# A transformer block with soft mixture of experts: sums for the output bias moved into the last pair, the first expert's products reordered

## The chip, the cores and the metric

The kernel runs on one core of a Trainium2 chip. The metric is the device time in microseconds (us) of one execution. A core has five engines that work side by side, each through its own queue of instructions, and wait for each other by semaphores: TensorE (PE: matrix products into the banks of PSUM), VectorE (DVE), ScalarE (ACT), GpSimd (POOL) and SyncE (SP), which here only issues DMA transfers.

## The reference

512 tokens (8 images of 64) with 192 features each go through a patch embedding, an attention block within each image, and a feed-forward block with 32 experts, from which the time mostly comes. In float32:

```python
h = tok(x); h = h + attn(layernorm(h)); h = h + ffn(layernorm(h))
# ffn, with xn the normalized tokens and phin the normalized phi:
logits = einsum('bld,des->bles', xn, phin)            # 32 experts x 32 slots
d_w = softmax(logits, axis=-1)                        # over the slots of an expert
c_w = softmax(logits.reshape(b, l, E * S), axis=-1)   # over all 1024 slots
slots = einsum('bld,bles->besd', xn, d_w)
h1 = gelu(einsum('besd,edh->besh', slots, w1) + b1)   # 192 -> 768
eo = einsum('besh,ehd->besd', h1, w2) + b2            # 768 -> 192
out = einsum('bkd,blk->bld', eo.reshape(b, E * S, d), c_w)
```

## The kernel before

The feed-forward block keeps the accuracy of float32 by splitting each operand into a high part (rounded) and a low part (the rest): high times high, high times low and low times high are summed. ScalarE makes the high parts of the weights (`w1h`, `w2s`) and copies results out of PSUM, VectorE makes the low parts (`w1l`, `w2s`, `hl`) and half of the high parts of the hidden layer (`hh`), GpSimd scales the softmax weights.

**Loops.** The 32 experts run in 8 groups of four, and a group in two pairs, `u = 0` and `u = 1`. The first two groups and the last one (`first`, `last`) are written out, the others are a hardware loop. Each engine has a `body` that lists its work for a group; the order in these lists is the order in its queue, and everything else is held by semaphores.

**TensorE.** For a pair, `f1_pair` makes the first layer of both experts (`full_rows` over the first 128 features, `half_rows` over the other 64; six hidden tiles, two in a bank). Then `f2` makes the second layer: for each expert two halves of the rows, `r = 0` and `r = 1`, each with its own bank. A half is six times two products, the high one (L1071, 384 columns) and the low one (L1072, 192 columns). One tile `t` of the hidden layer is ready after ScalarE's gelu (`gelu_bank`), the high part (`h_hi`, or `h_hi1` for tiles 2 and 3, which ScalarE makes at L425) and the low part (`h_lo`, VectorE's L594, two tiles each).

**Banks of the second layer** (`f2_bank_of`, L213): banks 0, 1 and then 2, 0 in the first pair of a group, banks 3, 4 and then again 3, 4 in the second. Where a bank comes back, the product waits with `eo_add` until VectorE has added high and low part of the earlier half (`eot`, L790) from it; before that ScalarE has copied the low part out (`eol`, L531).

**The bias of the second layer** isn't added to each expert. `totals` (VectorE, L754) works out from the softmax sums how much weight each expert has for each token (`uR`, then `ru`, the reciprocal of the whole sum); it signals `gate_up`. `sum_transposes` (TensorE, L1099) turns `uR`, ScalarE copies it to `gateT` (L551), and `output_bias` (L1115) multiplies it with the biases at the very end, between the combination of group 6 and that of group 7. `combine` (L1087) sums the experts' outputs, which DMA has turned around into `eog` (the last group: `phi_in_rows`). The last part waits for the transfer of expert 31.

**Start.** Before the first expert TensorE runs `FILL` products of ones (`keep_busy`, L956). The slots of the first expert come first out of PSUM (`slots_hi_first`, L440 on ScalarE, then `slots_lo_first`, L618 on VectorE), those of experts 1 to 3 afterwards. ScalarE loads the gelu table just before the first gelu.

Of the kernel before, what the change touches and what calls it, by code (L numbers as in the profile page):

```python
# [11 lines left out]
F32 = mybir.dt.float32  # L12
# [18 lines left out]
L2_EPS2 = 1e-24  # L31
WARM_UP = 11
PIECES = 6
FILL = 5
POOL_TILE = 2
SB = S // 2
D1 = D + 1
# [12 lines left out]
def vit_block(nc, xT, wtokT, wattnA, wattnC, phi, b2, wts, out):  # L50
# [3 lines left out]
    with ctx:  # L54
# [155 lines left out]

            return R[:, 3 * (u ^ second) + k, :]

        def f2_bank_of(u, second, r):  # L213

            return R[:, ((0, 1), (2, 0))[second][r] if u == 0 else 3 + r, :]

        def images(x, par):

# [154 lines left out]
        def _(act):  # L373
# [146 lines left out]
            def body(j, first, last):  # L520
                for u in range(2):
                    a, i = j * EG + 2 * u, 2 * u
                    more = not (last and u == 1)
                    grp, nxt = j + u, (2 * u + 2) % EG

                    def low_copy(second, r):

                        e = a + second
                        act.wait_ge(f2_bank, e * 2 + (r + 1))
                        wait(act, eo_add, e * 2 + (r - 1))  # L530
                        nc.scalar.activation(eol[:, r, :], f2_bank_of(u, second, r)[:, D:2 * D],  # L531
                                             ACT.Copy).then_inc(eo_cp, 1)

                    gelu(a, 0, i, j)
                    gelu(a + 1, 1, i + 1, j)
                    if more:
                        w1_split(a + 2, 0, nxt, grp)
                    low_copy(0, 0)
                    if u == 1:
                        act.wait_ge(cwT_mm, j + 1)  # L540
                        if not last:
                            wait(act, comb, j)
                        nc.scalar.activation(cwT_last if last else cwT[:, :], R[:, G, :], ACT.Copy).then_inc(cwT_up, 1)
                    if more:
                        w1_split(a + 3, 1, nxt + 1, grp)
                    low_copy(0, 1)
                    if u == 1 and not last:
                        slots_hi(j + 1)
                    if last and u == 0:
                        act.wait_ge(gT_mm, 1)  # L550
                        nc.scalar.activation(gateT[:, :], R[0:3 * E, 4, :], ACT.Copy).then_inc(gT_up, 1)  # L551
                    if more:
                        w2_split(a + 2, 0, nxt, grp)
                    low_copy(1, 0)
                    low_copy(1, 1)
                    if more:
                        w2_split(a + 3, 1, nxt + 1, grp)
# [4 lines left out]
        def _(dve):  # L562
# [213 lines left out]
            def body(j, first, last):  # L776
                for u in range(2):
                    a, i = j * EG + 2 * u, 2 * u
                    more = not (last and u == 1)
                    grp, nxt = j + u, (2 * u + 2) % EG  # L780

                    def add_low(second, r):

                        e = a + second
                        dve.wait_ge(eo_cp, e * 2 + (r + 1))
                        if u == 1:
                            dve.wait_ge(eo_in[second], j * EO_IN + EO_IN)
                        elif not first:
                            dve.wait_ge(eo_in[2 + second], j * EO_IN)
                        nc.vector.tensor_tensor(eot[:, 2 * second + r, :], f2_bank_of(u, second, r)[:, 0:D], eol[:, r, :],  # L790
                                                ALU.add).then_inc(eo_add, 1)

                    h_split(a, 0)
                    h_split(a + 1, 1)
                    if u == 0 and last:
                        totals()
                    if first and u == 0:
                        dve.wait_ge(w1_lo, 2)
                        dve.wait_ge(w2_lo, 2)
                    if more:  # L800
                        w1_split(a + 2, 0, nxt, grp)
                    add_low(0, 0)
                    if more:
# [25 lines left out]
        def _(pe):  # L829
# [166 lines left out]
            def f1_pair(a, j, u, first_group, last_group):  # L996
# [7 lines left out]
                def full_rows(second):  # L1004

                    slot = 2 * u + second
                    for t in range(HT):
# [5 lines left out]
                        if second and t % 2:  # L1013
                            y.then_inc(f1_bank, 1)

                def half_rows(second):

                    slot = 2 * u + second
# [18 lines left out]
                if first:  # L1037
                    pe.wait_ge(far_cp, 2 * NT - 1)
                if u == 0:
                    pe.wait_ge(sl_lo, 2 if first else j * 4 + 4 + MORE)  # L1040
                elif last_group:
                    pe.wait_ge(gT_up, 1)
                full_rows(0)
                if first:
                    pe.wait_ge(sl_lo, 4)
                half_rows(0)
# [9 lines left out]
                    combine(j - 1, False)  # L1056
                full_rows(1)

            def f2(e, u, second, r):

                par = second
                bank = f2_bank_of(u, second, r)
                if r == 0:
                    pe.wait_ge(w2_lo, e + 1)
                if second and not (u == 0 and r == 0):
                    pe.wait_ge(eo_add, e * 2 - (1 if u == 0 or r == 0 else 0))
                for t in range(HT):
                    if r == 0 and t % 2 == 0:
                        pe.wait_ge(h_lo, e * 3 + (t // 2 + 1))
                    rows = slice(P * r, P * r + P)  # L1070
                    mm(bank[:, 0:2 * D], hh[:, par, t, rows], w2s[:, par, t, :], start=(t == 0), stop=False)  # L1071
                    x = mm(bank[:, 0:D], hl[:, par, t, rows], w2s[:, par, t, 0:D], start=False, stop=(t == HT - 1))  # L1072
                x.then_inc(f2_bank, 1)

            def combine(j, last):

# [17 lines left out]
            def sum_transposes():  # L1094

                pe.wait_ge(gate_up, 1)
                pe.wait_ge(gelu_bank, (NG - 1) * 12 + 6)
                for t in range(NT):
                    x = nc.tensor.transpose(R[0:3 * E, 4, P * t:P * t + P], uR[:, t, :].bitcast(F32), ident[:, :])  # L1099
                x.then_inc(gT_mm, 1)  # L1100

            def weight_transposes(j):
# [15 lines left out]
            def body(j, first, last):  # L1118
                for u in range(2):
                    a = j * EG + 2 * u  # L1120
                    f1_pair(a, j, u, first, last)
                    f2(a, u, 0, 0)
                    if u == 1:
                        weight_transposes(j)
                    f2(a, u, 0, 1)
                    if u == 1 and not last:
                        slots(j + 1)
                    f2(a + 1, u, 1, 0)
                    if u == 0 and last:
                        sum_transposes()  # L1130
                    f2(a + 1, u, 1, 1)

            groups(pe, body, 2)
            combine(NG - 2, False)
# [50 lines left out]
```

## Time and profile before

| what | value |
|---|---|
| median of 3 runs | 305.63 us (305.3 to 305.95) |
| the profiled execution: its time | 305.52 us |
| its span, first to last instruction | 303.7 us |
| TensorE busy | 295.3 us (97%) |
| VectorE busy | 247.7 us (82%) |
| ScalarE busy | 221.3 us (73%) |
| GpSimd busy | 74.8 us (25%) |
| mean granted TensorE clock | 0.997 of full speed |

The span leaves out 1.82 us of the profiled execution's time (305.52 less 303.7), which lie before the first and behind the last instruction. A busy share tells how full an engine was, not whether its idle time mattered: that is read from the timelines around the idle time. Ends of matrix products are modelled and overlap with the next, so the start of the next one is what counts; the distance of two starts is called a step here.

### The profile page before, as it was taken

Reading aid. Unit: us, or ns where it says so; the run is one execution under the profiler, and the core shown is the slowest. Engines: PE = TensorE matmul, PEld = TensorE weight load, DVE = VectorE, ACT = ScalarE, POOL = GpSimd, SP = SyncE. Lnnn points to the kernel's source line nnn. Section 1 sums busy time; section 2 is a strip of 40 time slices with the busy share of each in tenths; the row PEclk is TensorE's granted clock in tenths of the full one; section 3 lists DMA queues with packets and bytes.
Section 4 is the critical chain, followed back from the end, with each engine's and each line's share of the span. In section 5 each row is a group of like instructions: output and inputs, shape, how many; then the busy total and the mean of one; then the engine's idle time right before and its main releaser. Section 6 shows DMA issues by size and latency. Waiting matters only on the chain.

```text
span 303.7 us, 7603 instructions
## 1 busy us (share of the span) xinstructions
PE 295.3 (97%) x2604; PEld 279.1 (92%) x2604; DVE 247.7 (82%) x437; ACT 221.3 (73%) x486; POOL 74.8 (25%) x111
## 2 busy tenths in 40 slices
PE   7999999999999999999999999999999999998995
PEld 7998678899999999999999999999999999998993
DVE  0568998989798979887988889897979797969751
ACT  1379689969686969586968696878688767877740
POOL 1274568035003500340033202230124003500000
PEclk9999999999999999999999999999999999999998
DMA  7992000828180847076616653474438352910112
GB/s 252 376 411 78 0 2 0 311 65 317 43 312 8 278 136 293 20 231 186 237 74 182 233 189 122 128 266 149 183 71 319 108 230 57 325 35 12 41 41 65
DMA packets 20430, 48.50 MB, mean 160 GB/s; under 512 B 2266, under 2 KB 11452, under 8 KB 20412
## 3 DMA queue, kind: packets, MB, share of 16 engines
q1 hardware_dynamic: 20412, 48.26, 46.4%
q8 instruction: 11, 0.18, 0.3%
q14 instruction: 7, 0.06, 0.1%
HBM read 41.56 MB, written 0.39 MB: 138 GB/s over the span
## 4 chain that ended last, share of the span: by engine, by line
PE 83%; DVE 7%; ACT 6%; DMA 2%; issue 1%; SPq 0%; DVEq 0%; ACTq 0%
PE R L1071 24%; PE R L1010 22%; PE R L1026 11%; PE R L1072 11%; PE R L969 5%; PE Y L1087 4%; PE R L860 3%; DMA pe_exp<-xT_dram 2%; ACT hf L418 1%; PE R L1107 1%; DVE mE L683 1%; DVE hl L594 1%; DVE pe_exp L691 1%; ACT w2s L405 1%; ACT pe_exp L502 1%
## 5 line engine op out<-in xcount | busy, mean ns | idle before, releaser
L1071 PE MATMUL R<-w2s,hh 128*128 128x384 f32 x384 | 112.8, 362 | 1.5 <-DVE eot L790 1.2
L418 ACT ACTIVATE hf<-R,raw 128x256 f32<-128x256 f32 x192 | 73.8, 495 | 31.6 <-PE R L1026 25.8
L1072 PE MATMUL R<-w2s,hl 128*128 128x192 f32 x384 | 96.1, 250 | 0.0
L1071 PEld LDWEIGHTS R<-w2s,hh 128*128 128x128 f32 x384 | 72.2, 188 | 3.1 <-DVE eot L790 1.7
L1072 PEld LDWEIGHTS R<-w2s,hl 128*128 128x128 f32 x384 | 73.4, 191 | 0.0
L594 DVE TENSOR_TENSOR hl<-hf,hh 128x512 fp32r<-128x512 f32 x96 | 64.3, 698 | 3.3
L1010 PE MATMUL R<-xABh,w1h 128*128 128x256 f32 x192 | 56.4, 294 | 0.0
L1010 PE MATMUL R<-xABl,w1h 128*128 128x256 f32 x192 | 54.2, 282 | 0.0
L1010 PE MATMUL R<-xABh,w1l 128*128 128x256 f32 x192 | 54.2, 282 | 0.0
L316 POOL TENSOR_TENSOR dwn<-pe_exp,rE 128x128 f32 (+1 forms) x32 | 20.0, 649 | 127.0 <-DVE rE L717 125.4
L591 DVE CAST hh<-hf 128x512 fp32r<-128x512 f32 x64 | 28.7, 449 | 22.8 <-ACT hf L418 22.6
L581 DVE TENSOR_TENSOR w2s<-raw,w2s 128x1152 fp32r<-128x1152 f32 x30 | 40.2, 1339 | 3.9 <-ACT w2s L405 3.8
L576 DVE TENSOR_TENSOR w1l<-raw,w1h 128x1152 fp32r<-128x1152 f32 x30 | 41.9, 1396 | 0.0
L316 POOL TENSOR_TENSOR cws<-pe_exp,tE 128x128 f32 (+1 forms) x32 | 30.1, 968 | 38.8 <-PE R L1107 38.8
L1010 PEld LDWEIGHTS R<-xABh,w1h 128*128 128x128 f32 x192 | 36.5, 190 | 3.0 <-issue 1.7
L400 ACT ACTIVATE w1h<-raw 128x1152 fp32r<-128x1152 f32 x32 | 39.1, 1223 | 0.0
L531 ACT ACTIVATE eol<-R 128x192 f32<-128x192 f32 x64 | 23.7, 370 | 20.8 <-PE R L1072 20.8
L405 ACT ACTIVATE w2s<-raw 128x1152 fp32r<-128x1152 f32 x32 | 38.2, 1193 | 0.0
L1010 PEld LDWEIGHTS R<-xABl,w1h 128*128 128x128 f32 x192 | 36.7, 191 | 0.0
L1010 PEld LDWEIGHTS R<-xABh,w1l 128*128 128x128 f32 x192 | 36.6, 191 | 0.0
L1026 PE MATMUL R<-xCh,w1h 64*128 64x256 f32 x192 | 28.9, 297 | 0.5 <-issue 0.5
L1026 PE MATMUL R<-xCl,w1h 64*128 64x256 f32 x192 | 27.2, 279 | 0.0
(187 smaller groups left out, 436.0 us busy)
## 6 DMA issues: line engine op xcount, KB each, us to landing
raw<-wts_dram SPq DMA_DIRECT2D x32, 579.0 KB, 5.3
raw<-wts_dram SPq DMA_DIRECT2D x32, 576.0 KB, 4.0
eog<-eot SPq DMA_DIRECT2D x56, 96.0 KB, 3.3
pe_exp<-xT_dram SPq DMA_DIRECT2D x4, 384.0 KB, 6.1
phi_in_rows<-phi_dram SPq DMA_DIRECT2D x1, 768.5 KB, 7.6
phi_in_rows<-eot SPq DMA_DIRECT2D x8, 96.0 KB, 2.8
eog<-wtokT_dram SPq DMA_DIRECT2D x1, 672.0 KB, 4.8
wat<-wattnA_dram SPq DMA_DIRECT2D x1, 193.0 KB
```

Of the source, the lines that this page charges most:

```text
L316: return nc.gpsimd.tensor_tensor(dst[:, t, :].rearrange("p (e s) -> p e s", s=S), pe_exp[:, t, bass.ds(j * GC, GC)].rearrange("p (e s) -> ...
L400: nc.scalar.activation(w1h[:, par, :], raw[:, slot, 0:W1], ACT.Copy).then_inc(w1_hi, 1)
L405: nc.scalar.activation(w2s[:, par, :, 0:D], raw[:, slot, W1:W1 + W2].rearrange("p (t d) -> p t d", t=HT), ACT.Copy).then_inc(w2_hi, 1)
L418: g = nc.scalar.activation(hf[:, at:at + ROWS], f1_bank_of(slot // 2, par, k)[:, m * ROWS:(m + 1) * ROWS], ACT.Gelu, bias=raw[:, slot, W1 ...
L576: nc.vector.tensor_tensor(w1l[:, par, :], raw[:, slot, 0:W1], w1h[:, par, :].bitcast(F32), ALU.subtract).then_inc(w1_lo, 1)
L581: nc.vector.tensor_tensor(w2s[:, par, :, D:2 * D], raw[:, slot, W1:W1 + W2].rearrange("p (t d) -> p t d", t=HT), w2s[:, par, :, 0:D].bitca ...
L591: nc.vector.tensor_copy(hh[:, par, 2 * k:2 * k + 2, :], hidden(par, k)).then_inc(h_hi, 1)
L594: nc.vector.tensor_tensor(hl[:, par, 2 * k:2 * k + 2, :], hidden(par, k), hh[:, par, 2 * k:2 * k + 2, :].bitcast(F32), ALU.subtract).then_ ...
L1010: y = mm(tile_of(second, t), w[:, second, c], x[:, slot, :], start=(not second and p == 0 and t % 2 == 0), stop=(second == 1 and p == 2), ...
L1026: y = mm(tile_of(second, t), w[rows, second, c], x[rows, slot, :], start=(second == 1 and p == 0 and t in BANK_FIRST), stop=(second == 0 a ...
L1071: mm(bank[:, 0:2 * D], hh[:, par, t, rows], w2s[:, par, t, :], start=(t == 0), stop=False)
L1072: x = mm(bank[:, 0:D], hl[:, par, t, rows], w2s[:, par, t, 0:D], start=False, stop=(t == HT - 1))
```

## The change

Four edits are made. In what follows expert numbers count from 0, so the last group has experts 28 to 31, and its last pair is 30 and 31.

1. `totals` (VectorE), `sum_transposes` (TensorE) and the copy to `gateT` (ScalarE) move from the first pair of the last group to its last pair. The transposes go to bank 2 instead of 4. The wait for `gT_up` ahead of the last pair's first layer goes.
2. The second layer of expert 31 goes to banks 0 and 1 instead of 3 and 4 (`last` in `f2_bank_of`), and doesn't wait for `eo_add` any more.
3. `full_rows` of the first expert becomes `first_rows`: 12 products with the slots' high part first, which wait for `sl_hi` instead of `sl_lo`, then the 6 with the low part. `FILL` goes from 5 to 3.
4. The second layer of the first expert becomes `f2_first`: tiles 0 and 1 for both banks, then the high products of tiles 2 and 3 for both banks, then their low ones, then tiles 4 and 5.

```diff
-FILL = 5
+FILL = 3
+SUM_BANK = 2
...
+        def f2_bank_of(u, second, r, last=False):
+
+            if u == 0:
+                return R[:, ((0, 1), (2, 0))[second][r], :]
+            return R[:, r if last and second else 3 + r, :]
...
-                    if last and u == 0:
-                        act.wait_ge(gT_mm, 1)
-                        nc.scalar.activation(gateT[:, :], R[0:3 * E, 4, :], ACT.Copy).then_inc(gT_up, 1)
                     if more:
                         w2_split(a + 2, 0, nxt, grp)
                     low_copy(1, 0)
+                    if last and u == 1:
+                        act.wait_ge(gT_mm, 1)
+                        nc.scalar.activation(gateT[:, :], R[0:3 * E, SUM_BANK, :], ACT.Copy).then_inc(gT_up, 1)
                     low_copy(1, 1)
...
                     h_split(a, 0)
                     h_split(a + 1, 1)
-                    if u == 0 and last:
+                    if u == 1 and last:
                         totals()
...
+                def first_rows():
+
+                    for high in (True, False):
+                        if not high:
+                            pe.wait_ge(sl_lo, 2)
+                        for t in range(HT):
+                            c = slice(P * t, P * t + P)
+                            for w, x in ((w1h, xABh), (w1l, xABh)) if high else ((w1h, xABl),):
+                                mm(tile_of(0, t), w[:, 0, c], x[:, 0, :], start=(high and w is w1h and t % 2 == 0),
+                                   stop=False, skip_group_check=True)
...
                 if u == 0:
-                    pe.wait_ge(sl_lo, 2 if first else j * 4 + 4 + MORE)
-                elif last_group:
-                    pe.wait_ge(gT_up, 1)
-                full_rows(0)
+                    pe.wait_ge(*((sl_hi, 2) if first else (sl_lo, j * 4 + 4 + MORE)))
+                first_rows() if first else full_rows(0)
...
-                if second and not (u == 0 and r == 0):
+                if second and not (r == 0 if u == 0 else last):
                     pe.wait_ge(eo_add, e * 2 - (1 if u == 0 or r == 0 else 0))
...
+            def f2_first():
+
+                pe.wait_ge(w2_lo, 1)
...
+                pe.wait_ge(h_lo, 1)
+                for r in range(2):
+                    pe.wait_ge(gelu_bank, r + 1)
+                    for t in (0, 1):
+                        step(t, r, True, True)
+                pe.wait_ge(h_hi1, 1)
+                for r in range(2):
+                    for t in (2, 3):
+                        step(t, r, True, False)
+                pe.wait_ge(h_lo, 2)
+                for r in range(2):
+                    for t in (2, 3):
+                        step(t, r, False, True)
+                pe.wait_ge(h_lo, 3)
+                for r in range(2):
+                    for t in (4, 5):
+                        x = step(t, r, True, True)
+                    x.then_inc(f2_bank, 1)
...
             def sum_transposes():

                 pe.wait_ge(gate_up, 1)
-                pe.wait_ge(gelu_bank, (NG - 1) * 12 + 6)
+                pe.wait_ge(gelu_bank, NG * 12)
                 for t in range(NT):
-                    x = nc.tensor.transpose(R[0:3 * E, 4, P * t:P * t + P], uR[:, t, :].bitcast(F32), ident[:, :])
+                    x = nc.tensor.transpose(R[0:3 * E, SUM_BANK, P * t:P * t + P], uR[:, t, :].bitcast(F32), ident[:, :])
...
-                    if u == 0 and last:
+                    if u == 1 and last:
                         sum_transposes()
```

**TensorE, last group.** The queue before, between the two halves of expert 29's second layer (first pair of the last group; `uR` are the experts' weights, L1071 and L1072 the high and the low product):

```order
L1071 MATMUL R<-w2s,hh 128x384
L1072 MATMUL R<-w2s,hl 128x192
L1099 MATMUL R<-ident,uR 96x128 [waits gelu_bank,gate_up]
L1099 MATMUL R<-ident,uR 96x128 x3
L1071 MATMUL R<-w2s,hh 128x384 [waits eo_add]
L1072 MATMUL R<-w2s,hl 128x192
L1071 MATMUL R<-w2s,hh 128x384
L1072 MATMUL R<-w2s,hl 128x192
```

The same place of the changed kernel (its L1083 and L1084 are L1071 and L1072 of before):

```order
L1083 MATMUL R<-w2s,hh 128x384
L1084 MATMUL R<-w2s,hl 128x192
L1083 MATMUL R<-w2s,hh 128x384 [waits eo_add]
L1084 MATMUL R<-w2s,hl 128x192
L1083 MATMUL R<-w2s,hh 128x384
```

And the changed kernel's queue between the two halves of expert 31's second layer, in the last pair:

```order
L1083 MATMUL R<-w2s,hh 128x384
L1084 MATMUL R<-w2s,hl 128x192
L1143 MATMUL R<-ident,uR 96x128 [waits gelu_bank,gate_up]
L1143 MATMUL R<-ident,uR 96x128 x3
L1083 MATMUL R<-w2s,hh 128x384
L1084 MATMUL R<-w2s,hl 128x192
```

The four transposes have gone from ahead of the product that waits for `eo_add` in the first pair, and stand one pair later, ahead of a product that waits for nothing.

**VectorE, last group.** The queue before, behind the split of expert 29's hidden layer (L758 to L765 is `totals`, L576 the low part of expert 30's first weights, L790 the first sum of expert 28):

```order
L594 TENSOR_TENSOR hl<-hf,hh 128x512 [waits h_hi]
L758 CAST b2r<-b2s 96x192 [waits b2_in,tE_up]
L759 TENSOR_TENSOR b2r<-b2s,b2r 32x192 [waits dve_link]
L760 TENSOR_TENSOR uE<-sE,tE 128x128
L761 CAST uR<-uE 128x4x32 [waits dve_link]
L762 TENSOR_TENSOR uR<-uE,uR 128x4x32 [waits dve_link]
L763 CAST uR<-uE 128x4x32
L764 TENSOR_REDUCE uS<-uE 128x4
L765 RECIPROCAL ru<-uS 128x4 [waits dve_link]
L576 TENSOR_TENSOR w1l<-raw,w1h 128x1152 [waits w1_hi]
L790 TENSOR_TENSOR eot<-R,eol 128x192 [waits eo_in2,eo_cp]
```

The changed kernel's queue behind the split of expert 31's hidden layer (its L793 are the sums of expert 30):

```order
L597 TENSOR_TENSOR hl<-hf,hh 128x512 [waits h_hi]
L761 CAST b2r<-b2s 96x192 [waits b2_in,tE_up]
L762 TENSOR_TENSOR b2r<-b2s,b2r 32x192 [waits dve_link]
L763 TENSOR_TENSOR uE<-sE,tE 128x128
L764 CAST uR<-uE 128x4x32 [waits dve_link]
L765 TENSOR_TENSOR uR<-uE,uR 128x4x32 [waits dve_link]
L766 CAST uR<-uE 128x4x32
L767 TENSOR_REDUCE uS<-uE 128x4
L768 RECIPROCAL ru<-uS 128x4 [waits dve_link]
L793 TENSOR_TENSOR eot<-R,eol 128x192 [waits eo_in0,eo_cp] x2
```

The eight instructions of `totals` are now ahead of expert 30's sums instead of ahead of expert 30's weights and expert 28's sums.

**TensorE, first pair.** The queue before, at the start of the first expert's second layer (first bank, six tiles):

```order
L1071 MATMUL R<-w2s,hh 128x384 [waits h_lo,w2_lo]
L1072 MATMUL R<-w2s,hl 128x192
L1071 MATMUL R<-w2s,hh 128x384
L1072 MATMUL R<-w2s,hl 128x192
L1071 MATMUL R<-w2s,hh 128x384 [waits h_lo]
L1072 MATMUL R<-w2s,hl 128x192
L1071 MATMUL R<-w2s,hh 128x384
L1072 MATMUL R<-w2s,hl 128x192
L1071 MATMUL R<-w2s,hh 128x384 [waits h_lo]
L1072 MATMUL R<-w2s,hl 128x192
L1071 MATMUL R<-w2s,hh 128x384
L1072 MATMUL R<-w2s,hl 128x192
```

The changed kernel (L1095 is the high product, L1097 the low one; `gelu_bank` and `h_hi1` are the waits that `f2_first` adds):

```order
L1095 MATMUL R<-w2s,hh 128x384 [waits gelu_bank,h_lo,w2_lo]
L1097 MATMUL R<-w2s,hl 128x192
L1095 MATMUL R<-w2s,hh 128x384
L1097 MATMUL R<-w2s,hl 128x192
L1095 MATMUL R<-w2s,hh 128x384 [waits gelu_bank]
L1097 MATMUL R<-w2s,hl 128x192
L1095 MATMUL R<-w2s,hh 128x384
L1097 MATMUL R<-w2s,hl 128x192
L1095 MATMUL R<-w2s,hh 128x384 [waits h_hi1]
L1095 MATMUL R<-w2s,hh 128x384 x3
L1097 MATMUL R<-w2s,hl 128x192 [waits h_lo]
L1097 MATMUL R<-w2s,hl 128x192 x3
```

The two banks now take turns, so that eight products in place of four lie ahead of the first that needs tiles 2 and 3, and the high ones of these no longer wait for the low part. The number of products is the same.

## Rows read from the trace of the kernel before

**Rows 1.** The page: chain that ended last, by engine; clock in 40 slices.

```profile
PEclk9999999999999999999999999999999999999998
...
PE 83%; DVE 7%; ACT 6%; DMA 2%; issue 1%; SPq 0%; DVEq 0%; ACTq 0%
```

**Rows 2.** TensorE's timeline, last group, first pair: start us, us, instruction, idle before.

```profile
277.51 0.60 PE L1099 MATMUL R<-ident,uR 128*96 128x128 f32 x4
...
279.32 0.44 PE L1071 MATMUL R<-w2s,hh 128*128 128x384 f32 x1 [1.22 <-DVE eot L790]
...
281.12 0.30 PE L1010 MATMUL R<-xABh,w1h 128*128 128x256 f32 x1
```

**Rows 3.** VectorE's timeline, last group: totals and the sums around them.

```profile
275.69 0.25 DVE L758 CAST b2r<-b2s 96x192 fp32r<-96x192 f32 x1
...
277.13 0.22 DVE L763 CAST uR<-uE 128x128 fp32r<-128x128 f32 x1
...
277.67 1.33 DVE L576 TENSOR_TENSOR w1l<-raw,w1h 128x1152 fp32r<-128x1152 f32 x1
...
278.92 0.35 DVE L790 TENSOR_TENSOR eot<-R,eol 128x192 f32<-128x192 f32 x1
...
291.24 0.35 DVE L790 TENSOR_TENSOR eot<-R,eol 128x192 f32<-128x192 f32 x1
```

**Rows 4.** TensorE's timeline, group 6, same place: second half and next first layer.

```profile
246.15 0.36 PE L1071 MATMUL R<-w2s,hh 128*128 128x384 f32 x1
...
247.85 0.30 PE L1010 MATMUL R<-xABh,w1h 128*128 128x256 f32 x1
```

**Rows 5.** TensorE's timeline, last group, last pair and the closing combination.

```profile
289.66 0.60 PE L1107 MATMUL R<-ident,cws 128*128 128x128 f32 x4
...
290.36 0.36 PE L1071 MATMUL R<-w2s,hh 128*128 128x384 f32 x1
...
293.21 0.36 PE L1071 MATMUL R<-w2s,hh 128*128 128x384 f32 x1
...
297.36 0.87 PE L1087 MATMUL Y<-phi_in_rows,xT 96*64 96x192 f32 x8
```

**Rows 6.** ScalarE's timeline, last group: copy of the sums, a low-part copy.

```profile
278.15 0.59 ACT L551 ACTIVATE gateT<-R 96x512 fp32r<-96x512 f32 x1 [1.15 <-PE R L1099]
...
293.69 0.33 ACT L531 ACTIVATE eol<-R 128x192 f32<-128x192 f32 x1 [1.38 <-PE R L1072]
```

**Rows 7.** DMA issues from 285 us on: KB each, median us to landing.

```profile
phi_in_rows<-eot SPq DMA_DIRECT2D x4, 96.0 KB, 2.8
```

**Rows 8.** TensorE's timeline, first pair of the first group.

```profile
44.69 1.38 PE L956 MATMUL R<-ones 128*128 128x128 f32 x10
...
45.83 0.36 PE L1010 MATMUL R<-xABh,w1h 128*128 128x256 f32 x1
...
49.94 0.38 PE L1026 MATMUL R<-xCh,w1h 64*128 64x256 f32 x2 [0.46 <-issue]
...
53.46 0.34 PE L1071 MATMUL R<-w2s,hh 128*128 128x384 f32 x1
...
54.47 0.44 PE L1071 MATMUL R<-w2s,hh 128*128 128x384 f32 x1 [0.30 <-DVE hl L594]
...
59.32 0.44 PE L1071 MATMUL R<-w2s,hh 128*128 128x384 f32 x1
```

**Rows 9.** ScalarE's and VectorE's timelines, same stretch.

```profile
50.87 2.30 ACT L418 ACTIVATE hf<-R,raw 128x256 f32<-128x256 f32 x6
...
53.03 0.66 ACT L425 ACTIVATE hh<-hf 128x512 fp32r<-128x512 f32 x1
...
48.83 1.01 DVE L618 TENSOR_TENSOR xCl<-R,xCh 128x384 fp32r<-128x384 f32 x2
...
57.64 1.35 DVE L576 TENSOR_TENSOR w1l<-raw,w1h 128x1152 fp32r<-128x1152 f32 x1
...
58.91 0.35 DVE L790 TENSOR_TENSOR eot<-R,eol 128x192 f32<-128x192 f32 x1
```

More of the change, by code:

```diff
@@ L211, in f1_bank_of @@
             return R[:, 3 * (u ^ second) + k, :]
-        def f2_bank_of(u, second, r):
-            return R[:, ((0, 1), (2, 0))[second][r] if u == 0 else 3 + r, :]
+        def f2_bank_of(u, second, r, last=False):
+            if u == 0:
+                return R[:, ((0, 1), (2, 0))[second][r], :]
+            return R[:, r if last and second else 3 + r, :]
         def images(x, par):
@@ L530, in low_copy @@
                         wait(act, eo_add, e * 2 + (r - 1))
-                        nc.scalar.activation(eol[:, r, :], f2_bank_of(u, second, r)[:, D:2 * D],
+                        nc.scalar.activation(eol[:, r, :], f2_bank_of(u, second, r, last)[:, D:2 * D],
                                              ACT.Copy).then_inc(eo_cp, 1)
@@ L789, in add_low @@
                             dve.wait_ge(eo_in[2 + second], j * EO_IN)
-                        nc.vector.tensor_tensor(eot[:, 2 * second + r, :], f2_bank_of(u, second, r)[:, 0:D], eol[:, r, :],
-                                                ALU.add).then_inc(eo_add, 1)
+                        nc.vector.tensor_tensor(eot[:, 2 * second + r, :], f2_bank_of(u, second, r, last)[:, 0:D],
+                                                eol[:, r, :], ALU.add).then_inc(eo_add, 1)
                     h_split(a, 0)
                     h_split(a + 1, 1)
-                    if u == 0 and last:
+                    if u == 1 and last:
                         totals()
@@ L1057, in f1_pair, with f2 @@
                 full_rows(1)
-            def f2(e, u, second, r):
+            def f2(e, u, second, r, last=False):
                 par = second
-                bank = f2_bank_of(u, second, r)
+                bank = f2_bank_of(u, second, r, last)
                 if r == 0:
                     pe.wait_ge(w2_lo, e + 1)
-                if second and not (u == 0 and r == 0):
+                if second and not (r == 0 if u == 0 else last):
                     pe.wait_ge(eo_add, e * 2 - (1 if u == 0 or r == 0 else 0))
@@ L1073, in f2, with step @@
                 x.then_inc(f2_bank, 1)
+            def f2_first():
+                pe.wait_ge(w2_lo, 1)
+                def step(t, r, high, low):
+                    bank = f2_bank_of(0, 0, r)
+                    rows = slice(P * r, P * r + P)
+                    if high:
+                        x = mm(bank[:, 0:2 * D], hh[:, 0, t, rows], w2s[:, 0, t, :], start=(t == 0), stop=False)
+                    if low:
+                        x = mm(bank[:, 0:D], hl[:, 0, t, rows], w2s[:, 0, t, 0:D], start=False, stop=(t == HT - 1))
+                    return x
+                pe.wait_ge(h_lo, 1)
[16 more added lines that the diff above has]
+                    x.then_inc(f2_bank, 1)
             def combine(j, last):
@@ L1121, in body @@
                     f1_pair(a, j, u, first, last)
[L1122 to L1125, printed above, removed]
+                    if first and u == 0:
+                        f2_first()
+                    else:
+                        f2(a, u, 0, 0)
+                        if u == 1:
+                            weight_transposes(j)
+                        f2(a, u, 0, 1)
                     if u == 1 and not last:
                         slots(j + 1)
-                    f2(a + 1, u, 1, 0)
-                    if u == 0 and last:
+                    f2(a + 1, u, 1, 0, last)
+                    if u == 1 and last:
                         sum_transposes()
-                    f2(a + 1, u, 1, 1)
+                    f2(a + 1, u, 1, 1, last)
             groups(pe, body, 2)
```

## Prediction

> **What bounds the kernel now.** The page comes first. TensorE was busy 97% of the span, the chain that ended last runs over it for 83%, and its clock is full in every slice but the very last [rows 1]. So time can be won only where TensorE stands still or does something needless. A list of waits then shows for TensorE in the expert groups next to nothing between the first group and the last one: the change touches the only two places with gaps. I read those in the timelines of the engines on both sides.
>
> The gap in the last group is plain. The four transposes of the sums start at 277.51, and the next product only at 279.32, after 1.22 us of idle that the first sum of expert 28 (`eot`) ended [rows 2]. VectorE shows why that sum is late: it spends 275.69 to 277.67, 1.98 us, on `totals`, and the low part of a weight and the sum come behind it, at 277.67 and 278.92 [rows 3]. In group 6, without `totals`, the same half runs right through: 1.70 us from its first product at 246.15 to the next first layer at 247.85 [rows 4]; in the last group the same stretch, behind the idle time, took 281.12 − 279.32 = 1.80 [rows 2].
>
> The gaps in the first pair are smaller: 0.46 us of idle before 49.94 and 0.30 before 54.47 [rows 8]. At 59.32 a third product starts right after VectorE's first sum, which ends at 58.91 + 0.35 = 59.26 [rows 8, 9]. That last one decides what gaps ahead of it are worth.
>
> **Edit 1, what it gives.** `totals` gone from the first pair, expert 28's sum ends 1.98 us earlier: 278.92 + 0.35 − 1.98 = 277.29 [rows 3]. TensorE, without the transposes, comes to the product that wants it at 277.51 [rows 2]. So it starts there, with 0.22 us to spare, and 279.32 − 277.51 = 1.81 us go. The half behind it takes 1.70 instead of 1.80, as in group 6 [rows 2, 4]. The last pair starts **1.91 us** earlier, at 279.21. VectorE and ScalarE follow TensorE in that pair, so I shift their times by 1.91 too.
>
> **Edit 1, what it costs in the last pair.** TensorE has four transposes more. The same number of transposes of `cws` stands in this pair already: from 289.66 to the next product at 290.36 are 0.70 us, where a step of a high and a low product takes 1.70 / 6 = 0.28 [rows 4, 5]. So four cost **0.42 us**. They come where the second half of expert 31 started, at 293.21 − 1.91 = 291.30 [rows 5].
>
> Do they wait? `gate_up` needs the first six instructions of `totals`, 277.13 + 0.22 − 275.69 = 1.66 us, and these begin where VectorE began expert 30's first sum: 291.24 + 1.66 − 1.91 = 290.99 [rows 3]. 0.31 us to spare. Expert 30's first sum then ends at 291.24 + 1.98 + 0.35 − 1.91 = 291.66. Behind it are its second sum, about 0.3 later, ScalarE's low copy of expert 31, due at 293.69 − 1.91 = 291.78 [rows 6], and a transfer that lands 2.8 us later [rows 7], near 294.8, when the closing combination wants it at 297.36 − 1.49 = 295.87 [rows 5]. ScalarE's copy of the sums, 0.59 us [rows 6], comes behind that low copy, from about 292.1 to 292.7, while TensorE still runs the last half (291.30 + 0.42 + 1.70 = 293.42). If this cover were gone it would cost up to its 0.59. All four are hidden, two of them by little.
>
> **Edit 2** is worth nothing against before, but edit 1 needs it. TensorE reaches expert 31's first half at 293.21 − 1.70 − 1.91 = 289.60 [rows 4, 5]. In bank 3 it would have to wait for expert 30's sum until 291.66, 2.06 us, and the gain would be gone. In bank 0 it waits for nothing.
>
> **Edits 3 and 4.** Ten records of the five filling products take 45.83 − 44.69 = 1.14 us [rows 8], so three take 0.68, and the first layer may start at 45.37, 0.46 earlier. But expert 1's part at 49.94 wants a low part of the slots that VectorE makes from 48.83 to 49.84 [rows 8, 9], and nothing of the change is ahead of that in VectorE's queue. The 0.46 become idle time at 49.94. The second layer starts at 53.46 as before [rows 8]. There `f2_first` puts eight products ahead of the high part of tiles 2 and 3, which ScalarE ends at 53.03 + 0.66 = 53.69 [rows 9]; four steps are 1.13 us, so TensorE comes there at 54.59 and doesn't wait. Two steps from 53.46 lead to 54.03, and before, the third began at 54.47: 0.44 us are saved, with a slow restart like the 0.10 above, 0.54. But twelve steps and six of the next expert lead from 53.46 to 58.56, and there the product wants the sum that ends at 59.26. This sum stands behind a weight's low part (57.64), behind the splits of both hidden layers, which follow ScalarE's gelus from 50.87 on [rows 9]; ScalarE starts these after it has loaded their table, and not when TensorE lets it. So the 0.54 also turns into a wait, of 0.76 us in place of 0.2. **Sum: 0.** What before doesn't show is four low products in a row: between nothing extra and a whole step each instead of a third, 4 × 0.19 = 0.76, which is just the slack. I take 0, as one low product alone already fits into a third of a step.
>
> **Sum.** −1.81 − 0.10 + 0.42 = −1.49 us. The profiled execution took 305.52, so 304.03; the median of 305.63 gives 304.14. I say 304.1, 0.5% less.
>
> **The rivals.** *The clock drops, and it gets slower.* TensorE now stands still more in a small place: about 0.9 us before 49.94 and 0.76 before 59.32. If the clock fell to the lower of its two levels (1.2 instead of 2.4 GHz) there, each us of work would take two. It decides once the work done at half speed passes 1.49 + 0.61 = 2.10 us; the whole second layer of the pair at half speed, four halves of 1.70, would cost 6.8 and give 310.8. Against it: the idle 1.22 us in the last group and both gaps in the first left the clock full [rows 1, 2, 8]. The Trainium skill has this rival ("TensorE: Matmul & The Clock Gate", section "A second HAM failure mode: psum-queue depth-cycling"): a kernel that went through its PSUM banks in turn, with short pauses between the groups of products, swung between half and full clock. By that rule `f2_first`, which takes its two banks in turn, would lose; the trace speaks against it so far.
>
> *The slacks in the last group don't hold.* `gate_up` has 0.31, the sum of expert 28 has 0.22. If either comes late by as much as the margin again, 0.2 to 0.4 are lost; with both, and ScalarE's 0.59 uncovered, up to 1.2. Time 304.3 to 305.3, likeliest 304.5. For it: a chain of small dependent instructions on VectorE, read from one execution. Against it: I shifted rows of the same instructions.
>
> *The first pair gives its gain after all.* If VectorE's sum at 58.91 came earlier, for instance since its inputs were late through TensorE, up to 0.54 more: 303.6. Against it: the chain behind ScalarE's table load.
>
> *The change does nothing.* If another wait held the product at 279.32 as long as the sum did, 305.6. ScalarE's and VectorE's queues show none.
>
> **How the numbers follow.** Forecast 0.78 (303.8 to 304.4); slacks 0.10; first pair 0.06; nothing 0.03; clock 0.03. A measurement of this kernel can tell 0.2%, 0.61 us, from no change. Faster: 0.78 + 0.06 and most of the 0.10, 0.92. Same: the rest of it and the nothing, 0.05. Slower: 0.03. The range goes from 303.5 (first pair, and some spread) to 304.9 (slacks).
>
> **What the profile of the changed kernel should show.** No idle time before expert 29's second half; a last pair that starts 1.9 us earlier; four transposes in it without idle time ahead; expert 31's first half without a wait; TensorE's idle time in the first pair grown to 0.9 at expert 1's part and to 0.7 or so ahead of expert 1's second half, none in between, and VectorE's first sum at 58.9 as before. I am wrong if that sum moves, if TensorE waits for `gate_up`, or if the closing combination waits longer than before for expert 31's transfer.

## The result, and the profile after

The changed kernel takes 303.88 us (median of 5 runs, 303.55 to 303.97); beside it before took 305.31. The ratio is 0.9947, with a 95% interval from 0.9936 to 0.9958: 0.5% faster (the two medians alone give 0.9953, 1.43 us). The profiled execution took 303.95 us, its span is 302.2 us, against 303.7 before.

I read the profile after in the order of the steps. TensorE's timeline in the last group, first pair, at the second half of expert 29's second layer (start us, us, instruction):

```profile
277.31 0.25 PE L1084 MATMUL R<-w2s,hl 128*128 128x192 f32 x1
277.40 0.36 PE L1083 MATMUL R<-w2s,hh 128*128 128x384 f32 x1
...
279.11 0.30 PE L1013 MATMUL R<-xABh,w1h 128*128 128x256 f32 x1
```

The product that stood idle for 1.22 us [rows 2] now follows its predecessor at 277.40, one low product's step of 0.09 behind, and 1.71 us later the last pair begins: 279.11 instead of 281.12. VectorE's timeline of the last group shows where `totals` went:

```profile
275.59 1.35 DVE L579 TENSOR_TENSOR w1l<-raw,w1h 128x1152 fp32r<-128x1152 f32 x1
276.85 0.35 DVE L793 TENSOR_TENSOR eot<-R,eol 128x192 f32<-128x192 f32 x1
...
289.24 0.25 DVE L761 CAST b2r<-b2s 96x192 fp32r<-96x192 f32 x1
...
290.68 0.22 DVE L766 CAST uR<-uE 128x128 fp32r<-128x128 f32 x1
...
291.23 0.61 DVE L793 TENSOR_TENSOR eot<-R,eol 128x192 f32<-128x192 f32 x2
292.05 0.36 DVE L793 TENSOR_TENSOR eot<-R,eol 128x192 f32<-128x192 f32 x1 [0.21 <-ACT eol L534]
```

The low part of expert 30's weights starts right at 275.59, expert 28's sum ends at 276.85 + 0.35 = 277.20, and `totals` fills 289.24 to 291.23. `gate_up` is given at 290.68 + 0.22 = 290.90. The last pair on TensorE and the closing combination:

```profile
287.65 0.60 PE L1151 MATMUL R<-ident,cws 128*128 128x128 f32 x4
...
288.36 0.36 PE L1083 MATMUL R<-w2s,hh 128*128 128x384 f32 x1
...
289.78 0.36 PE L1083 MATMUL R<-w2s,hh 128*128 128x384 f32 x1
...
291.49 0.60 PE L1143 MATMUL R<-ident,uR 128*96 128x128 f32 x4
291.84 0.42 PE L1083 MATMUL R<-w2s,hh 128*128 128x384 f32 x1
...
293.70 1.52 PE L1131 MATMUL Y<-eog,cwT 128*64 128x192 f32 x16
...
295.77 2.44 PE L1131 MATMUL Y<-phi_in_rows,xT 96*64 96x192 f32 x24
```

The transposes of the sums (L1143) start at 291.49 without idle time ahead, 0.59 after `gate_up`. Expert 31's first half starts at 289.78, 1.8 us before expert 30's first sum is there (291.23 + 0.35 = 291.58), since its banks are free. ScalarE's timeline has the copy of the sums in a gap:

```profile
291.69 0.33 ACT L534 ACTIVATE eol<-R 128x192 f32<-128x192 f32 x1 [1.38 <-PE R L1084]
292.12 0.59 ACT L557 ACTIVATE gateT<-R 96x512 fp32r<-96x512 f32 x1
293.81 0.33 ACT L534 ACTIVATE eol<-R 128x192 f32<-128x192 f32 x1 [1.09 <-PE R L1084]
```

Then the first pair. TensorE's timeline there:

```profile
44.60 0.94 PE L959 MATMUL R<-ones 128*128 128x128 f32 x6
45.29 0.36 PE L1027 MATMUL R<-xABh,w1h 128*128 128x256 f32 x1
...
49.85 0.39 PE L1040 MATMUL R<-xCh,w1h 64*128 64x256 f32 x2 [0.92 <-issue]
...
53.36 0.34 PE L1095 MATMUL R<-w2s,hh 128*128 128x384 f32 x1
...
54.48 0.88 PE L1095 MATMUL R<-w2s,hh 128*128 128x384 f32 x4
55.20 0.58 PE L1097 MATMUL R<-w2s,hl 128*128 128x192 f32 x4
...
59.22 0.44 PE L1083 MATMUL R<-w2s,hh 128*128 128x384 f32 x1 [0.54 <-DVE eot L793]
```

and VectorE's, the two instructions that TensorE waits for:

```profile
48.74 1.01 DVE L621 TENSOR_TENSOR xCl<-R,xCh 128x384 fp32r<-128x384 f32 x2
...
58.82 0.35 DVE L793 TENSOR_TENSOR eot<-R,eol 128x192 f32<-128x192 f32 x1
```

The first layer starts at 45.29 instead of 45.83; 0.09 of these 0.54 us are scatter (this profile runs 0.09 ahead of the one before, as the next paragraph shows), and the rest comes back as idle time: 0.92 us before 49.85, where it was 0.46 [rows 8]. `f2_first` runs from 53.36 without a pause, and before 59.22 there are 0.54 of idle time where there was next to none. As a step, the distance to the high product ahead of it, this is 0.99 us instead of 0.29: a wait of 0.70, where 0.76 was forecast. The sum that this product waits for starts at 58.82; before it was 58.91 [rows 9].

**Reading two profiles against each other.** The time of an execution scatters by some tenths ahead of the experts, where the inputs arrive. VectorE's low part of the slots, at 48.83 before and at 48.74 after, is a mark behind that scatter: nothing of the change is ahead of it. In the profiles of this study it lies anywhere from 48.30 to 49.16. Differences from this mark on are sharper than differences of times:

| kernel | mark | mark to first layer of expert 2 | from there to the `cws` transposes of the last group | on to the first closing product | on to the last group's combination | mark to end of span |
|---|---|---|---|---|---|---|
| before | 48.83 | 12.28 | 228.55 | 5.63 | 2.07 | 254.87 |
| the full change | 48.74 | 12.27 | 226.64 | 6.05 | 2.07 | 253.46 |

So the first pair gave 0.01 us, the last group's first pair 1.91, and the transposes took 0.42 back: 1.50. Behind the start of the last combination the full change's profile is 0.09 longer, which leaves 254.87 − 253.46 = 1.41. The wait for expert 31's transfer isn't the cause: inside this combination TensorE's weight loads stand idle for it for 0.39 us in the kernel before and for 0.40 us in the changed one:

```profile
298.92 1.17 PEld L1087 LDWEIGHTS Y<-phi_in_rows,xT 32*64 32x64 f32 x16 [0.39 <-DMA phi_in_rows<-eot]
```

```profile
297.34 1.17 PEld L1131 LDWEIGHTS Y<-phi_in_rows,xT 32*64 32x64 f32 x16 [0.40 <-DMA phi_in_rows<-eot]
```

### The profile page after: what moved, and what is told of

It is laid out like the page before. It is cut to its first block, busy times and chain, and to the rows that moved or that the text cites. A ratio compares the mean times of both kernels' runs of the same rounds, so it can differ in the third digit from the quotient of the medians.

```text
span 302.2 us, 7595 instructions
## 1 busy us (share of the span) xinstructions
PE 295.0 (98%) x2600; PEld 279.5 (92%) x2600; DVE 247.5 (82%) x437; ACT 221.3 (73%) x486; POOL 74.8 (25%) x111
## 4 chain that ended last, share of the span: by engine, by line
PE 82%; DVE 7%; ACT 5%; DMA 3%; SPq 1%; issue 1%; DVEq 0%
PE R L1083 24%; PE R L1013 22%; PE R L1040 12%; PE R L1084 11%; PE R L972 5%; PE Y L1131 3%; DMA pe_exp<-xT_dram 2%; PE R L863 1%; PE R L1151 1%; DVE hl L597 1%; DVE mE L686 1%; DMA phi_in_rows<-eot 1%; DVE pe_exp L694 1%; ACT w2s L408 1%; ACT hf L421 1%
## 5 line engine op out<-in xcount | busy, mean ns | idle before, releaser
L1083 PE MATMUL R<-w2s,hh 128*128 128x384 f32 x372 | 109.2, 362 | 0.5 <-DVE eot L793 0.5
L1084 PE MATMUL R<-w2s,hl 128*128 128x192 f32 x372 | 93.1, 250 | 0.0
L1083 PEld LDWEIGHTS R<-w2s,hh 128*128 128x128 f32 x372 | 69.9, 188 | 1.6 <-DVE eot L793 0.8
L1084 PEld LDWEIGHTS R<-w2s,hl 128*128 128x128 f32 x372 | 71.1, 191 | 0.0
L1013 PE MATMUL R<-xABh,w1h 128*128 128x256 f32 x186 | 54.6, 293 | 0.0
L1013 PE MATMUL R<-xABl,w1h 128*128 128x256 f32 x186 | 52.5, 282 | 0.0
L1013 PE MATMUL R<-xABh,w1l 128*128 128x256 f32 x186 | 52.5, 282 | 0.0
L1013 PEld LDWEIGHTS R<-xABh,w1h 128*128 128x128 f32 x186 | 35.3, 190 | 3.0 <-issue 1.7
L1013 PEld LDWEIGHTS R<-xABl,w1h 128*128 128x128 f32 x186 | 35.5, 191 | 0.0
L1013 PEld LDWEIGHTS R<-xABh,w1l 128*128 128x128 f32 x186 | 35.5, 191 | 0.0
```

What stands on the lines that cost most here:

```text
L1013: y = mm(tile_of(second, t), w[:, second, c], x[:, slot, :], start=(not second and p == 0 and t % 2 == 0), stop=(second == 1 and p == 2), ...
```

## Experiments

Each kernel is told against before, which ran beside it on the same chip (medians 305.43 to 305.56 in the three series), and by its profile from the mark on. The full change ran a second time as a base:

> The full change once more, beside the others of this series. 1.4 to 1.5 below before, as the first time; it is the base for the next three.

Measured: 303.94 us, ratio 0.9951 (0.9937 to 0.9965), 253.45 us from the mark on; it repeats.

### One half of the change at a time

**Only the last group.** The full change with the first pair of before:

```diff
-FILL = 3
+FILL = 5
...
-                    pe.wait_ge(*((sl_hi, 2) if first else (sl_lo, j * 4 + 4 + MORE)))
-                first_rows() if first else full_rows(0)
+                    pe.wait_ge(sl_lo, 2 if first else j * 4 + 4 + MORE)
+                full_rows(0)
...
-                    if first and u == 0:
-                        f2_first()
-                    else:
-                        f2(a, u, 0, 0)
...
```

> The kernel before with the edits in the last group alone (totals, transposes and copy in the last pair, expert 31 in banks 0 and 1); the first pair is that of before. By my sum all of the gain is here: minus 1.49 us against before, so about 303.8 to 303.9, and the same as the full change within 0.2. If the first pair carried a part of the gain, this kernel would be up to 0.5 slower than the full change.

Measured: 304.28 us, ratio 0.9958 (0.9944 to 0.9973). The interval holds the full change's 0.9947. From the mark to the end of the span are 253.50 us, 0.04 more than with the full change. The median is 0.4 above the 303.8 to 303.9 that I expected, and the ratio 0.0007 to 0.0011 above those of the two runs of the full change, 0.2 to 0.3 us, which the intervals can't tell from nothing. Within that, the gain is all here.

**Only the first pair.** The full change with `totals`, the transposes, the copy, the wait for `gT_up` and the banks of expert 31 as before:

> The kernel before with the edits in the first pair alone (3 filling products, high products first, the second layer bank by bank); the last group is that of before. By my sum 0: TensorE comes 0.5 us earlier to a product that waits for VectorE's first sum, and waits longer. About 305.3. If the gain reached the end it would be 304.8; if pauses in the first pair brought the clock down, above 306.

Measured: 305.51 us, ratio 1.0 (0.9991 to 1.0009), 254.89 from the mark on, where before has 254.87. Its list of waits has both waits for VectorE's sums, the lengthened one and the one in the last group (engine, line, what it waited for: us in total, times, longest):

```profile
PE R L1085 <- DVE eot L793: 1.8, 2, 1.2
...
PE R L1040 <- issue: 0.9, 1, 0.9
```

1.8 us are 0.54 in the first pair and 1.2 in the last group, and 0.9 is the idle time before expert 1's part. The first pair moves no time at all.

### What the first pair's order is worth without the wait

If the order really saves 0.5 us that a wait takes back, it must show where the wait is gone. Expert 1's second half waits because bank 0 comes back too early. In the first group the two banks `Y`, which sum up the output later, are still free:

```diff
-        def f2_bank_of(u, second, r, last=False):
+        def f2_bank_of(u, second, r, last=False, start=False):

+            if start and u == 0 and second and r:
+                return Y[:, 1, :]
             if u == 0:
...
-                if second and not (r == 0 if u == 0 else last):
+                if second and not (r == 0 or start if u == 0 else last):
                     pe.wait_ge(eo_add, e * 2 - (1 if u == 0 or r == 0 else 0))
```

(`start` is true in the first group.) With the full change:

> The full change, and in the first pair of the first group expert 1's second half goes to a bank that nothing else uses there (one of the two that sum the output later), so that it doesn't wait for VectorE's first sum. The trace of the changed kernel has a step of 0.99 us at this wait (58.23 to 59.22) where an unheld one has 0.29, and 0.08 of slow restart: 0.78 less if TensorE alone sets the pace from there on, about 303.1. If VectorE, which is not faster by this, holds TensorE at one of its next waits, part or all of it comes back: 303.1 to 303.9.

Measured: **303.36 us, ratio 0.9928 (0.9912 to 0.9945)**, the fastest kernel of this study. TensorE's timeline at the place where it waited:

```profile
58.55 0.37 PE L1085 MATMUL R<-w2s,hh 128*128 128x384 f32 x1
...
58.84 0.36 PE L1085 MATMUL Y<-w2s,hh 128*128 128x384 f32 x1
...
60.58 0.30 PE L1015 MATMUL R<-xABh,w1h 128*128 128x256 f32 x1
```

The product into `Y` comes 0.29 after the high product ahead of it: no wait. From the mark to the first layer of expert 2 are 60.58 − 49.06 = 11.52 us instead of 12.27, so 0.75 are won, and 252.64 to the end instead of 253.46: they stay won. VectorE's sum is where it was, 10.07 behind the mark, and TensorE doesn't meet it again later. The same edit on the kernel before:

> The kernel before, and expert 1's second half in the first pair goes to a bank that nothing else uses there, so that it doesn't wait for VectorE's first sum. In the trace of before this wait costs 0.19 in the step and 0.08 of restart: 0.27 less than before. The full change gained 0.8 by the same edit; the difference, 0.5, is what the first pair's new order saves and hands over to the wait. If this kernel gains 0.8 as well, the new order is worth nothing even without the wait.

Measured: 305.12 us, ratio 0.9988 (0.9979 to 0.9997). From the mark to the first layer of expert 2 are 12.02 us, 0.26 less than before. 0.75 less 0.26 is 0.49: that is what the new order gives, and what the full change hands over to the wait.

### Are the other banks of expert 31 needed?

```diff
-            return R[:, r if last and second else 3 + r, :]
+            return R[:, 3 + r, :]
...
-                if second and not (r == 0 if u == 0 else last):
+                if second and not (u == 0 and r == 0):
```

> The full change, but expert 31's second layer is back in banks 3 and 4, with its waits for expert 30's sums. In the trace of the changed kernel TensorE starts expert 31's first half at 289.78, and expert 30's first sum ends at 291.58, so it should wait 1.8 us, with 0.1 for the restart: about 1.9 slower than the full change, 305.8, which is slower than before. If the other banks are of no use, the time stays at 303.9.

Measured: 306.29 us, ratio 1.0035 (1.002 to 1.0051), so slower than before; the 2.4 over the full change are more than the 1.9 expected. The ten executions fall into two clusters: six from 306.08 to 306.34, four from 307.16 to 307.72. The profiled one is of the upper cluster, and 256.98 from the mark on are 3.5 more than the full change has. Its timeline of TensorE:

```profile
291.32 0.41 PE L1083 MATMUL R<-w2s,hh 128*128 128x384 f32 x1 [1.73 <-issue]
...
291.66 0.36 PE L1083 MATMUL R<-w2s,hh 128*128 128x384 f32 x1
...
291.96 0.58 PE L1083 MATMUL R<-w2s,hh 128*128 128x384 f32 x1
...
294.11 1.05 PE L1143 MATMUL R<-ident,uR 128*96 128x128 f32 x4
...
295.39 0.36 PE L1083 MATMUL R<-w2s,hh 128*128 128x384 f32 x1
```

The idle time is the expected one, 1.73 us. But from 291.96 on a high product takes 0.58 instead of 0.36. The windows of this stretch name the reason (busy us and count of each engine, then the granted clock as a share of full speed, the share of DMA, GB/s):

```profile
289.60:291.30 1.70, 0.00 (x0) 0.01 (x1) 1.60 (x8) 0.33 (x1) 0.00 (x0) 1.00 0.00 0
...
292.00:293.00 1.00, 1.00 (x6) 1.00 (x5) 0.00 (x0) 0.00 (x0) 0.00 (x0) 0.50 0.38 97
293.00:294.00 1.00, 1.00 (x6) 1.00 (x5) 0.00 (x0) 0.00 (x0) 0.00 (x0) 0.50 0.39 100
294.00:295.00 1.00, 1.00 (x7) 0.97 (x6) 0.29 (x1) 0.33 (x1) 0.00 (x0) 0.50 0.00 0
295.00:296.00 1.00, 1.00 (x8) 1.00 (x8) 0.06 (x1) 0.59 (x1) 0.00 (x0) 0.84 0.00 0
```

The granted clock is 0.50, the lower of the two levels (1.2 GHz), from about 292 to 295.3. Behind the idle time TensorE started at the full clock, lost it 0.6 us later, and has it again at 295.39. I had counted the clock as a rival for the first pair; here it is, in a place where the change avoids it.

**Is it the idle time?** The same kernel again, and beside it one whose TensorE runs products of ones in place of the idle time, into the bank that the sums use later (`last` is passed on for the last pair alone, so that they run only there):

```diff
+                if last and second and r == 0:
+                    pe.wait_ge(gelu_bank, NG * 12)
+                    for _ in range(7):
+                        mm(R[:, SUM_BANK, 0:P], ones[:, :], ones[:, :], start=True, stop=True)
```

> The full change with expert 31 back in banks 3 and 4, once more, beside the next kernel. Two clusters again if the clock falls in some executions behind the 1.73 us of idle time: about 0.6 above before, and others 1.4 above that.

Measured: 306.72 us, ratio 1.0043 (1.0025 to 1.0061). Of twelve executions six lie from 305.74 to 306.44 with a mean clock of 0.996 or more, six from 307.01 to 308.33 with 0.990 to 0.994. The same split as the first time.

> The same kernel, but TensorE runs seven products of ones (0.23 us each, 1.6 in all) in place of most of its 1.73 us of idle time; the product behind them still waits for expert 30's sum. If the slow cluster comes from the clock falling behind idle time, it is gone: all executions at about 0.6 above before, and a clock of 1.00 in this stretch. If it comes from something else (the transfers, VectorE), it stays.

Measured: 305.8 us, ratio 1.0012 (1.0004 to 1.0021). All eleven executions lie from 305.43 to 306.61, with a mean clock of 0.996 or more; none is in the upper cluster. The window of the filled stretch:

```profile
289.60:291.30 1.70, 1.70 (x16) 1.70 (x15) 1.58 (x8) 0.33 (x1) 0.00 (x0) 1.00 0.00 0
292.00:294.00 2.00, 1.93 (x13) 1.93 (x14) 0.28 (x2) 0.00 (x0) 0.00 (x0) 1.00 0.23 57
```

TensorE did no more useful work than in the kernel with the old banks, and the long executions are gone. It was the idle time. At 305.8 the filled kernel is the 1.9 over the full change that the wait alone should cost. The lower clusters of the unfilled one, with medians of 306.2 and 306.1, lie 0.3 to 0.4 above it; both profiles of that kernel are of the upper cluster, so what these 0.3 to 0.4 us are isn't shown.

### How much room is behind totals

VectorE gets instructions ahead of `totals` whose result isn't used, n = 1, 3 and 5:

```diff
                     if u == 1 and last:
+                        for _ in range(n):
+                            link(nc.vector.tensor_tensor(dwn[:, :, :], xnp[:, :, 0:GC], xnp[:, :, 0:GC], ALU.add))
                         totals()
```

> The full change with one more VectorE instruction ahead of totals, of 128x512, about 0.7 us; its result isn't used. In the trace of the changed kernel gate_up comes at 290.90 and TensorE takes the transposes at 291.49, 0.59 later. So 0.1 of it should show, 0 to 0.2 slower than the full change. If totals lies on the path with its whole length, 0.7 slower.

Measured: 304.54 us, 0.6 over the full change of the same series (ratios 0.9971 and 0.9951 to before), 253.97 from the mark on instead of 253.46 (253.45 in its second profile): 0.5. More than the 0.2 that I allowed. TensorE's timeline shows two waits, of which I expected one:

```profile
291.65 0.36 PE L1085 MATMUL R<-w2s,hh 128*128 128x384 f32 x1
...
292.14 0.64 PE L1145 MATMUL R<-ident,uR 128*96 128x128 f32 x4
292.54 0.42 PE L1085 MATMUL R<-w2s,hh 128*128 128x384 f32 x1
...
296.79 2.97 PE L1133 MATMUL Y<-phi_in_rows,xT 96*64 96x192 f32 x32 [0.22 <-DMA phi_in_rows<-eot]
```

The transposes start 0.49 after the high product at 291.65 instead of 0.29 after it: 0.20, and the product behind them adds 0.05 of slower steps. The rest is at the end: the combination of the last group stands idle for a transfer, that of expert 30's outputs, and comes 2.36 us after the first closing product instead of 2.07. In this kernel expert 30's two sums end at 293.01 and the combination starts at 296.79, 3.78 later. The chain that ended last shows two parts of it (start us, us, what):

```profile
293.37 3.29 DMA phi_in_rows<-eot
296.65 0.14 issue
```

The second output is issued 0.36 after its sum, since SyncE is still at the first (an issue takes it 0.55); it lands 3.29 us later, and TensorE starts 0.14 behind that. In the full change the two sums end at 291.84, the same transfer lands at about 295.5, so that the combination could start at about 295.6, and it starts at 295.77. That slack is 0.15, and not the 1.1 which my text makes it.

> The full change with three such VectorE instructions ahead of totals, about 2.1 us in all. With 0.59 of slack TensorE stands idle for 1.5 before the transposes: 1.6 slower than the full change where the clock stays full. The kernel with the old banks stood idle for 1.7 and then ran at half clock for 3.2 us in its profile, and 4 of its 10 executions were 1.4 longer than the others; if 1.5 of idle time are enough for that too, some executions here are 3.0 slower.

Measured: 305.91 us, ratio 1.0016 (1.0007 to 1.0025), 2.0 over the full change; 255.35 from the mark on, 1.9 more. TensorE stood idle for 1.50 us, and the end adds its 0.31. All eleven executions lie from 305.42 to 306.51 with a mean clock of 0.997 or more: 1.50 us of idle time brought the clock down in none.

> The full change with five VectorE instructions of 0.71 us ahead of totals, 3.55 us in all; with 0.59 of slack TensorE stands idle for 2.9 before the transposes. With a full clock 3.55 - 0.59 + 0.2 for restart + 0.3 at the closing combination = 3.5 slower than the full change, 307.4. If idle time brings the clock down, it should fall here in nearly all executions, and the half of expert 31 behind it then takes up to 1.7 longer: 309.

Measured: 307.67 us, ratio 1.0083 (1.0051 to 1.0116). Four of six executions lie from 307.1 to 307.68, 3.1 to 3.7 over the full change's 304.0, as counted, with a clock of 0.996 or more. Two lie at 308.92 and 310.62, with 0.992 and 0.988. The profiled one is of these:

```profile
291.90:294.80 2.90, 0.12 (x2) 0.00 (x0) 2.71 (x8) 0.00 (x0) 0.00 (x0) 1.00 0.00 0
294.80:296.00 1.20, 1.02 (x7) 1.03 (x8) 1.02 (x5) 0.32 (x2) 0.00 (x0) 0.80 0.00 0
296.00:297.00 1.00, 1.00 (x6) 1.00 (x6) 0.36 (x1) 0.49 (x2) 0.00 (x0) 0.50 0.13 28
297.00:298.00 1.00, 1.00 (x5) 1.00 (x5) 0.00 (x0) 0.00 (x0) 0.00 (x0) 0.50 0.64 168
```

The clock fell behind 2.95 us of idle time, but in two executions of six, and not in nearly all as I had expected.

### The filling products

> The full change without any filling products ahead of the first expert (0 instead of 3). The first layer starts about 0.25 earlier and TensorE stands idle 1.2 instead of 0.92 us before expert 1's part. The time stays that of the full change, 1.4 to 1.5 below before, as long as the clock stays full; where it falls it would be 1 us or more longer.

Measured: 304.01 us, ratio 0.9951 (0.9938 to 0.9964), the same ratio as the full change had in the series before. TensorE stood idle for 1.11 us before expert 1's part (I had expected 1.2), and the mean clock of all five executions is 0.996 or more. In this kernel the filling products are worth nothing.

## Why the prediction was right, and where not

**The gain in the last group's first pair.** 1.81 for the transposes and the idle time and 0.10 for the restart; the trace has 1.91 together. The sum of expert 28 was there 0.20 ahead of the product that wants it (277.20 and 277.40), where 0.22 was forecast. Right.

**The cost in the last pair.** 0.42 us for four transposes; the trace has 0.42 (6.05 − 5.63). They don't wait, as I said. But I had their place wrong by a step: 293.21 [rows 5] is the last high product of expert 31's first half, and the second half starts one step of 0.28 later, at 293.49 in the trace of before. So the slack of `gate_up` is 0.59 (290.90 to 291.49) and not 0.31, and the wait which the other banks avoid is 1.8 us and not 2.06. The sum doesn't use the row.

**The hidden transfer.** My landing at 294.8 is 2.8 us behind the second sum, the median of four transfers [rows 7]. It leaves out that expert 30's two sums come together now: the second output waits 0.36 us in SyncE's queue behind the first, and issued right behind it takes 3.29 us to land. With 0.14 until TensorE starts, the run with one padding instruction has 3.78 us from the second sum to the product, which in the full change is about 295.6. It was still hidden, by 0.15 and not by 1.1. This was the thinnest cover of the change, and I had taken it for the thickest.

**The other banks.** Needed, as said, and more than said: without them the change is slower than before: by 0.3 us with the gap filled (305.8 and 305.47), and by 0.7 and 1.25 us in the medians of the two unfilled series, where the clock fell in about half of the executions (10 of 22).

**The first pair.** 0. Shown by the half that has it alone (1.0), by the half that lacks it, and by the free bank, which brings out the 0.49 us that are hidden (0.54 in my working). The four low products in a row, whose cost I could only bound, take 55.62 − 55.20 = 0.42 us or 0.10 each, where one alone takes 0.09: nothing.

**The rivals.** The clock didn't fall in the first pair, with 0.92 and 0.54 us of idle time one after the other, nor with 1.11 and no filling. The slacks held. The first pair didn't gain. That a kernel going through its banks in turn swings between the clocks (the Trainium skill, "TensorE: Matmul & The Clock Gate", section "A second HAM failure mode: psum-queue depth-cycling") the trace doesn't bear out here: `f2_first` takes its two banks in turn without a pause between them, the pauses around it are 0.92 and 0.54 us, and the granted clock is 1.00 throughout. Since nothing pauses between the two banks, this is no full test of that rule. But idle time did halve the clock of the kernel with the old banks, behind 1.73 us, in a place where the change has no gap.

## What to carry to other kernels

Work that is due once can be moved to where the engine that does it has idle time ahead, but first look what stands behind it in its queue, and which buffers that holds: here the move pays only together with two free banks. A saving that is followed by a wait for another engine, which doesn't come sooner by it, is worth nothing until that wait is gone; ask for the next wait on the same engine before you count it, and if there is one, whether a free buffer takes it away. For a landing count from the end of the work to the use of the data, with the issue queue in between, and not the transfer alone.

## What I hadn't expected of the hardware

The granted clock falls behind idle time, but not by its length alone: 1.22 us (before, 67 executions in three series, none with a mean clock under 0.995 or more than 0.6 us above its series' median) and 1.50 us (11 executions) never showed it, 1.73 us did in 10 of 22 executions, and 2.95 us in 2 of 6. In the profiles it fell after TensorE had taken up work again, 0.6 us later in one with the old banks and about 1.4 later in the other, and was full again some 3.3 us behind that. It cost 1.2 and 1.6 us, from the median of one cluster to that of the other. With seven cheap products in the gap it happened in none of 11 executions. Why it falls in some executions and not in others, none of these runs can tell.
